# The delta rule's levels as products that swap halves of partitions and tiles, into two banks, with the turned factor made anew at each level

## The edit

At each level the kernel no longer keeps XT. It computes E X and, as a product with the unit matrix, the turned X, both from XX; ScalarE copies both (1024 elements per partition) in one instruction; one product then gives the update of XX. The two tiles of a group and the two halves of the partitions are swapped in each product: the block at partitions 64r of tile x goes to partitions 64x of bank r. So 16 products use all four pairs of a half of the rows and a half of the columns of TensorE, and lie in two banks. After the fourth level one more set of products turns XX, and ScalarE copies it to XT for the rest. GpSimd's adding of the unit matrix to XT is gone. The order strings of all engines are new as well. `FOUR` is ((0, 0), (1, 1), (0, 1), (1, 0)), and was there before.

```diff
@@ -395,9 +396,9 @@
         self.rn = m("rn", 8 * NT)[:, :]
         self.AT = m("AT", 512)[:, :]
         self.MT = m("MT", 512)[:, :]
-        self.XXT = m("XXT", 1024)[:, :]
-        self.XX, self.XT = self.XXT[:, 0:512], self.XXT[:, 512:1024]
-        self.PP = m("PP", 512)[:, :]
+        self.XX = m("XX", 512)[:, :]
+        self.PX = m("PX", 1024)[:, :]
+        self.PP, self.XT0, self.XT = self.PX[:, 0:512], self.PX[:, 512:1024], self.PX[:, 0:512]
         self.ET = m("ET", 512)[:, :]
 
 
@@ -636,6 +637,21 @@
                 i = e.matmul(dst[r, n * a:n * a + n], left[r, 64 * a:64 * a + 64], right[r, 0:n] if shared else right[r, n * a:n * a + n], True, True)
             return i
 
+        def blocks4(ap, a=0, b=64):
+
+            return ap.rearrange("p (x h s) -> p x h s", x=2, h=4)[:, :, :, a:b]
+
+        def pe_swapped(e, s, left, right, at=0):
+
+
+
+            for h in range(4):
+                for r, x in FOUR:
+                    k = slice(64 * r, 64 * r + 64)
+                    i = e.matmul(ps(s, r)[64 * x:64 * x + 64, at + 64 * h:at + 64 * h + 64], left[k, x, h, :],
+                                 c("unit")[k] if right is None else right[k, x, h, :], True, True)
+            return i
+
         def pe_delta(e, s, G):
             B = DB[s]
             yield
@@ -682,22 +698,23 @@
             i.then_inc(*sig.inc(G, "d_kk"))
             yield
             e.wait_ge(*sig.at(G, "d_x0"))
-            pe_blocks(e, ps(s, 0), B.XT, c("unit"), 64, True).then_inc(*sig.inc(G, "d_x0T"))
+            pe_blocks(e, ps(s, 0), B.XT0, c("unit"), 64, True).then_inc(*sig.inc(G, "d_x0T"))
+            yield
+            XX4, PX4 = blocks4(B.XX), B.PX.rearrange("p (x a h s) -> p x a h s", x=2, a=2, h=4)
             yield
             for lv in range(4):
                 e.wait_ge(*sig.at(G, "d_ak", lv))
                 e.wait_ge(*sig.at(G, "d_xx", lv))
-                pe_blocks(e, ps(s, 1), B.ET, B.XX, 64).then_inc(*sig.inc(G, "d_pps", lv))
+                pe_swapped(e, s, blocks4(B.ET), XX4)
+                pe_swapped(e, s, XX4, None, 256).then_inc(*sig.inc(G, "d_pps", lv))
                 yield
                 e.wait_ge(*sig.at(G, "d_pp", lv))
-                if lv == 0:
-                    e.wait_ge(*sig.at(G, "d_xtP"))
-                if lv < 3:
-                    pe_blocks(e, ps(s, 0), B.XT, B.PP, 64)
-                    yield
-                pe_blocks(e, ps(s, 1 if lv < 3 else 0), B.PP, B.XT, 64).then_inc(*sig.inc(G, "d_xps", lv))
-                yield
-            e.wait_ge(*sig.at(G, "d_xtD"))
+                pe_swapped(e, s, PX4[:, :, 1], PX4[:, :, 0]).then_inc(*sig.inc(G, "d_xps", lv))
+                yield
+            e.wait_ge(*sig.at(G, "d_xx", 4))
+            pe_blocks(e, ps(s, 0), B.XX, c("unit"), 64, True).then_inc(*sig.inc(G, "d_xtT"))
+            yield
+            e.wait_ge(*sig.at(G, "d_xtA"))
             pe_blocks(e, ps(s, 1), B.XT, B.bv.rearrange("p t n -> p (t n)"), 48).then_inc(*sig.inc(G, "d_ups", 0))
             yield
             e.wait_ge(*sig.at(G, "d_u", 0))
@@ -781,8 +798,11 @@
             yield
             for lv in range(4):
                 e.wait_ge(*sig.at(G, "d_pps", lv))
-                e.activation(B.PP, ps(s, 1), ACT.Copy).then_inc(*sig.inc(G, "d_pp", lv))
-                yield
+                e.activation(v3(B.PX, 2), PSt[:, 2 * s:2 * s + 2, :], ACT.Copy).then_inc(*sig.inc(G, "d_pp", lv))
+                yield
+            e.wait_ge(*sig.at(G, "d_xtT"))
+            e.activation(B.XT, ps(s, 0), ACT.Copy).then_inc(*sig.inc(G, "d_xtA"))
+            yield
             for it in range(2):
                 e.wait_ge(*sig.at(G, "d_ups", it))
                 e.activation(B.UU, ps(s, 1)[:, 0:NT * 192], ACT.Copy).then_inc(*sig.inc(G, "d_u", it))
@@ -876,17 +896,14 @@
             e.tensor_tensor(v3(B.MT, n8), kk[:, :, 1, :], v3(B.ET, n8), ALU.mult).then_inc(*sig.inc(G, "d_at"))
             yield
             e.wait_ge(*sig.at(G, "d_at"))
-            e.tensor_tensor(v3(B.XT, n8), v3(B.AT, n8), bc(c("nm0"), 1, n8), ALU.mult).then_inc(*sig.inc(G, "d_x0"))
+            e.tensor_tensor(v3(B.XT0, n8), v3(B.AT, n8), bc(c("nm0"), 1, n8), ALU.mult).then_inc(*sig.inc(G, "d_x0"))
             yield
             e.wait_ge(*sig.at(G, "d_x0T"))
             e.tensor_tensor(v3(B.XX, n8), v3(ps(s, 0), n8), bc(c("unit"), 1, n8), ALU.add).then_inc(*sig.inc(G, "d_xx", 0))
             yield
             for lv in range(4):
                 e.wait_ge(*sig.at(G, "d_xps", lv))
-                if lv < 3:
-                    e.tensor_tensor(B.XXT, two, B.XXT, ALU.add).then_inc(*sig.inc(G, "d_xx", lv + 1))
-                else:
-                    e.tensor_tensor(B.XT, ps(s, 0), B.XT, ALU.add).then_inc(*sig.inc(G, "d_xtD"))
+                e.tensor_tensor(v3(B.XX, 2), PSt[:, 2 * s:2 * s + 2, 0:256], v3(B.XX, 2), ALU.add).then_inc(*sig.inc(G, "d_xx", lv + 1))
                 yield
             e.wait_ge(*sig.at(G, "d_rps"))
             e.tensor_tensor(B.RR, ps(s, 0)[:, 0:NT * 192], B.bv.rearrange("p t n -> p (t n)"), ALU.add).then_inc(*sig.inc(G, "d_rr"))
@@ -946,9 +963,6 @@
             n8 = 4 * NT
             e.wait_ge(*sig.at(G, "d_at"))
             e.tensor_tensor(v3(B.ET, n8), v3(B.AT, n8), bc(c("nm1"), 1, n8), ALU.mult).then_inc(*sig.inc(G, "d_ak", 0))
-            yield
-            e.wait_ge(*sig.at(G, "d_x0T"))
-            e.tensor_tensor(v3(B.XT, n8), v3(B.XT, n8), bc(c("unit"), 1, n8), ALU.add).then_inc(*sig.inc(G, "d_xtP"))
             yield
             for lv in range(4):
                 mask = ("nm2", "nm3", "nm4", "nn")[lv]
```

More of the change, by code:

```diff
@@ L85 @@
         "pool":
-            "rstd.d d_edge d_sq d_kb d_ak.0 d_xtP d_ak.1 d_mm d_ak.2 d_ak.3 d_ak.4 d_osq d_orn vz.x rstd.x m_yrstd m_x1 rstd.a0 m_xb.0 a_mk.0.0 a_mk.0.1 "
+            "rstd.d d_edge d_sq d_kb d_ak.0 d_ak.1 d_mm d_ak.2 d_ak.3 d_ak.4 d_osq d_orn vz.x rstd.x m_yrstd m_x1 rstd.a0 m_xb.0 a_mk.0.0 a_mk.0.1 "
             "a_mk.1.0 a_mk.1.1 rstd.b0 m_xr.0 rstd.mid m_x3 rstd.a1 m_xb.1 rstd.b1 m_xr.1 m_xi rstd.t",
@@ L168 @@
[L168 to L171, removed]
@@ L183 @@
-        "dve":
[L184 to L192, removed]
@@ L193 @@
-        "pool":
[L194 to L198, removed]
+            "110032231131330002223103102200001111001100333301103221220130120310201220120102102010123312132103203200032132132131213230303030210121220100321003030332"
@@ new lines @@
+            "021122110121001031202202212311231021310320100221231231133203303200312012121200000133032012301131230011230013201303223112201102120132003213103100312213"
+            "203233002311132303202212133133232223100100222030323033002011103331010103031022110221301201203022123121020120120012121332133223232120130111330032032322"
+            "203003100130110321303231223112031010012122012323202331121103011202201021132131203302321201201120331303003101130130113012013203302032013023011212321231"
+            "030313010012112003231233110000131122322333233230102123223233332223111122201003103031303112312133001013010313010101032212312010202002202133233121302302"
@@ new lines @@
+            "001102332323223232021031300310231231222300300130031101101211303003330102021211201301302230103221231210120233033033022321023210021003301203321302320011"
+            "001310310312230201221032031123221000033122301001332332303013123111223232313211323112120020032230132221332022333000012311120331010301101301012201220102"
+            "102112210201200331320132312322321331031110320320320321231300300320023202310312100000130311332112103212012303003311321122223231233032313032200122123023"
+            "1331231020030201223010310313132002100221103211310232310223212033233132311312312212332332301321210301312323231023",
@@ new lines @@
+        "act":
+            "133022101131330002223131003121003222321000110011031322330321201200120102010132110032000321121113232300303021201022210103301333010202110220110212320121"
+            "212312301232020013321312130330320012122100300310330120112130200011321303321212211001200232313130001122323233000231311030200222133013310320221101021221"
+            "032323311022110333210223032102301230301233310020003123121313223211201110300223222000301013011023131201220130230211212033121233321102120200211113230332"
+            "021201233011303001011313030110313203020310223011221223130330100111220320031113030102211322333023313010201122233013311322200112220103333021233322120130"
+            "313201231032233131020330023113111230000022322320210310031220120223130011300310112010330133103102212013220300223131211233020332020332203100231301030321"
+            "023221100001130313312020122001123221310002332013003332023030103111223232330111230011212020321313322210212213331102123122033123032201330120231020133001"
+            "200013321312211311100320203201203100332202220031301001010133333121210212030013122331123232233120332230223010323131100230022201301031331002010211221301"
+            "213223230123323312113312322123333203010212113323321023",
@@ new lines @@
```

(87 more changed lines are left out.)

25 lines of the change are left out of this document (removed), and 13 rows, old and new, of the table STEPS.

## The program it belongs to

```python
def step(S, inp):
    qt, kt, vt, bt, gt = inp
    S = S * jnp.exp(gt)[..., None, None]
    u = bt[..., None] * (vt - jnp.einsum('bhk,bhkv->bhv', kt, S))
    S = S + jnp.einsum('bhk,bhv->bhkv', kt, u)
    ot = jnp.einsum('bhk,bhkv->bhv', qt, S)
    return (S, ot)
_, o = jax.lax.scan(step, S0, (qT, kT, vT, bT, gT))
```

## Baseline

| | before |
|---|---|
| median of 3 executions | 2369.84 us (2367.78 to 2382.06) |
| the profiled execution, its own time | 2368.65 us |
| its span | 2366.8 us |
| TensorE products busy | 2017.6 us (85%) |
| TensorE weight loads busy | 1681.2 us (71%) |
| VectorE busy | 1704.2 us (72%) |
| ScalarE busy | 1203.9 us (51%) |
| GpSimd busy | 1166.3 us (49%) |
| chain that ended last | PE 52%, DVE 25%, POOL 10%, issue 7%, ACT 4% |

### Profiler output for the unedited kernel

The page is one execution under the profiler, slowest core; times in us unless marked ns, Lnnn a source line. Parts: engine busy times, 40 slices in busy tenths (PEclk is TensorE's granted clock), DMA queues, the critical chain, the costliest instruction groups (busy, mean ns, idle before and its releaser), DMA issues.

```text
span 2366.8 us, 64773 instructions
## 1 busy us (share of the span) xinstructions
PE 2017.6 (85%) x25996; PEld 1681.2 (71%) x25996; DVE 1704.2 (72%) x4619; ACT 1203.9 (51%) x2802; POOL 1166.3 (49%) x1408
## 2 busy tenths in 40 slices
PE   5999989899899998998989685994888897997981
PEld 3976768777687776876767464993677786886981
DVE  6688787887878878888778984224888888874232
ACT  5356775466744677446755342552433342443540
POOL 3674346752367533675245543445554513214476
PEclk7999999999999999999999896997998998998996
DMA  3000000000000000000000018992001000117993
GB/s 139 4 7 1 2 1 4 5 3 2 2 4 5 3 2 1 4 5 3 2 37 2 20 40 216 347 351 79 22 17 28 14 8 16 35 37 240 351 336 94
DMA packets 98044, 147.33 MB, mean 62 GB/s; under 512 B 32016, under 2 KB 72464, under 8 KB 97488
## 3 DMA queue, kind: packets, MB, share of 16 engines
q1 hardware_dynamic: 88656, 124.55, 15.6%
q0 software_dynamic: 9088, 18.63, 3.0%
HBM read 126.55 MB, written 16.58 MB: 60 GB/s over the span
## 4 chain that ended last, share of the span: by engine, by line
PE 52%; DVE 25%; POOL 10%; issue 7%; ACT 4%; DMA 2%; SPq 0%; POOLq 0%; DVEq 0%; ACTq 0%
PE PS L636 5%; PE PS L2016 5%; PE PS L2000 5%; PE PS L1519 4%; PE PS L1525 4%; POOL GOT L1667 3%; PE PS L1023 3%; PE PS L988 2%; DVE mx L1017 2%; PE PS L1088 2%; DVE P L1019 2%; PE PS L1038 2%; DVE zo L612 2%; PE PS L1087 2%; PE PS L1119 2%
## 5 line engine op out<-in xcount | busy, mean ns | idle before, releaser
L2029 ACT ACTIVATE wh<-PS,we 128x128 f32<-128x128 f32 x624 | 176.4, 372 | 203.6 <-PE PS L2000 202.9
L1913 POOL DMA_INDIRECT wx<-x,INV x156 | 149.2, 956 | 179.5 <-PE PS L2007 136.1
L1017 DVE TENSOR_REDUCE mx<-PS 128x8 f32<-128x512 f32 x256 | 176.6, 690 | 36.7 <-PE PS L999 24.7
L616 POOL TENSOR_TENSOR xrs<-xrs,Cs 128x2 f32<-128x2 f32 x112 | 80.4, 717 | 234.4 <-DVE xrs L608 232.6
L2016 PE MATMUL PS<-we,wh 128*128 128x128 f32 x1248 | 172.1, 280 | 22.0 <-DVE wxT L2046 20.9
L2000 PE MATMUL PS<-wxT,we 128*128 128x128 f32 x1248 | 169.7, 283 | 22.1 <-issue 11.4
L1019 DVE TENSOR_TENSOR P<-PS,mx 128x512 f32<-128x512 f32 x256 | 176.9, 691 | 8.9
L1540 ACT ACTIVATE eh<-PS 128x256 f32<-128x256 f32 x256 | 96.8, 384 | 160.2 <-PE PS L1519 155.9
L2016 PEld LDWEIGHTS PS<-we,wh 128*128 128x128 f32 x1248 | 155.7, 193 | 28.4 <-DVE wxT L2046 26.7
L1023 PE MATMUL PS<-Cs,P 128*128 128x128 f32 x1024 | 157.0, 284 | 22.1 <-ACT P L1413 12.9
L2000 PEld LDWEIGHTS PS<-wxT,we 128*128 128x128 f32 x1248 | 157.0, 199 | 24.0 <-issue 12.2
(11 more groups left out here) (349 smaller groups left out, 5613.4 us busy)
## 6 DMA issues: line engine op xcount, KB each, us to landing
we<-in_wf SPq DMA_DIRECT2D x78, 578.0 KB, 6.1
we<-in_wl SPq DMA_DIRECT2D x78, 578.0 KB, 6.5
yf<-wy SPq DMA_DIRECT2D x78, 64.0 KB, 5.7
ys<-wy SPq DMA_DIRECT2D x78, 64.0 KB, 6.4
x<-X SPq DMA_DIRECT2D x32, 128.0 KB, 2.1
R<-in_wa SPq DMA_DIRECT2D x1, 3072.0 KB, 14.9
wx<-x,INV POOLq DMA_INDIRECT x156, 5.8
X<-in_x SPq DMA_DIRECT2D x4, 512.0 KB, 15.0
```

What stands on the lines that cost most here:

```text
L1017: e.tensor_reduce(A.mx[r], S3, AX, ALU.max).then_inc(*o.inc())
L1913: e.indirect_dma_start(out=WB[s].x[n_ % 2], out_offset=None, in_=x1[half_of(q)], in_offset=bass.IndirectOffsetOnAxis(ap=INV[half_of(q)][:, ...
L2029: i = e.activation(B.h[:, 128 * f:128 * f + 128], ps(s, 1)[:, 128 * f:128 * f + 128], ACT.Relu, bias=w[:, 512 + f:513 + f])
```

## Measured

Faster: a run takes 1.0% less time than it did.

| | before | after |
|---|---|---|
| median | 2375.95 us (4 runs, 2367.78 to 2386.01) | 2354.64 us (4 runs, 2346.72 to 2358.82) |
| ratio | | 0.9895, 95% interval 0.986 to 0.9931 |
| span of the profiled execution | 2366.8 us | 2355.6 us |
| TensorE products busy | 2017.6 us | 1975.5 us |
| VectorE busy | 1704.2 us | 1670.2 us |

What follows compares the result with a forecast made beforehand. The prediction took TensorE to set the pace in the delta rule's stretch (busy 178.6 of 200 us); about +20 us from its work less about 12 for VectorE gave +8 us, so 2378 us, range 2330 to 2405.

Steps and rivals of the forecast that it cites:

- whatever streams: In the delta rule's level products on TensorE: a set of 16 products costs about 0.93 us, with 48 or 64 columns.
- four quadrants don't lower it: In the level products: a set in four quadrants still costs about 0.93 us, some 29 ns per record.
- the supposed floor of the engine: On TensorE: each record costs some 29 ns, whatever columns stream and however many quadrants are used.
- Forecast +30 us: TensorE's level products: 2 more sets in 16 groups, 32 x 0.93 = +30 us of work, about +20 counted as time.
- The other side that the prediction named: TensorE's level products: four quadrants halve the 29 ns; -58 us of work, about 2325 us; faster by over 1% had 0.22.
- Forecast -24 us of its work: VectorE's 48 level adds go from 1024 to 512 elements: about -24 us of work, about 12 us of time.
- forecast +42: ScalarE's 64 copies go from 512 to 1024 elements and 16 are added: some +42 us, mostly in its idle time.
- The forecast of +8 us: Whole kernel: about +20 us for TensorE, less about 12 for VectorE, gives +8 us.

## Review

### Why the prediction was wrong

The main cause of the measured outcome: the level products now run in all four quadrants of TensorE at once, and a set of 16 of them (32 records, since each fp32 product shows as two) is followed by the next after 0.51 us in place of 0.93. With the same new levels, copies, additions and order of work, but the products in the old two quadrants, the kernel took 2396.01 us (1.0074 of the kernel before, 1.0045 to 1.0102), and with four 2354.64 us (0.9895, 0.986 to 0.9931). That one difference is about 42 us, and decides between slower and faster.

**The step that failed.** The prediction (2378 us, slightly slower, range 2330 to 2405) had the sign wrong; the time lies inside its range. It read from the trace that a set costs 0.93 us "whatever streams" and that "four quadrants don't lower it". The readings were right: 48 and 64 columns in two quadrants took the same 0.92 and 0.94 us, and a score product in four quadrants with 128 columns took 1.03. The conclusion was not. That columns don't matter shows only that a record's time isn't set by its columns; it doesn't show that the whole engine handles one record at a time. A run with idle sets put in settled it: 64 records took about 3.7 us in one quadrant, 1.8 in two and 0.95 in four. With 32, 48 or 64 columns the busy time of four quadrants was alike (10.2, 10.0 and 9.4 us for 512 records). A record holds its own quadrant for about 58 ns, and 58 / 2 = 29 ns was the supposed floor of the engine.

The score product seemed to bear the floor out. Its 1.03 us were measured up to a product of another kind, before which sets of 64 columns in two quadrants took 1.03 us too. As it ran in four quadrants, that makes 1.03 us x 4 / 32 = 129 ns of a quadrant per record at most, about twice the 58 ns. So its twice as many columns must have cost what its twice as many quadrants gave; this is worked out from that row, and no run varied the columns above 64.

The Trainium skill, page "TensorEngine Tiling (Array Packing)", section "Key Properties", says that different tiles of the array can load weights and multiply in parallel; the trace agrees, with 0.51 us for 0.93. Its section "Instruction Overhead" says that a product with one column takes as long as one with 60; the trace agrees as far as it goes, as 32 columns cost as much as 64.

**TensorE's work.** Forecast +30 us; in busy time the level products and the last turn (the set that turns X after the fourth level) fell from 202.2 to 159.0 us, -43 us. The number of sets was counted rightly (13 a group for 11); with 12 at 0.51 and one at 0.93 they are 7.1 us a group for 10.2. The other side that the prediction named, "the 29 ns floor belongs to a quadrant's own turn", with -58 us of work and 2325 us, had the mechanism right. Its time was too low by 30 us: it put the work too low by 15 and turned 45 of the 58 us into time, where the kernel, with VectorE's relief besides, gained 21.

**VectorE.** Forecast -24 us of its work, measured 70.3 to 46.5 us, -23.8. That was right in size, and it was taken for 12 us of time. With 29.9 us of VectorE's work put back ahead of the additions of three levels, the kernel took 2377.41 us, 0.9993 of the kernel before, so it lost 0.98% or about 23 us (some 13 to 33 by the two intervals); with 37.8 us put back it took 2389.16 us and lost 1.5%, about 35 us. So VectorE's relief was rather undervalued. Whether this is VectorE's load as a whole or the length of a level's own chain these two runs don't separate: the instructions put back lengthened both, and brought a wait each. One more run bears on it. With the changed kernel's products issued one pair of quadrants after the other, a set lasted 0.98 us in place of 0.69, which lengthens a group's chain by at least 8 x 0.29 = 2.3 us, against 3 x 0.62 = 1.9 us for the 29.9 us put back; the kernel took 2359.73 us, 5 more. That points to VectorE's load, but weakly: the intervals of the two ratios allow up to some 16 us, and this run's granted clock was the higher one (0.938 for 0.935).

**What a microsecond of either engine costs.** All products in two quadrants made TensorE busy 66.9 us more in all (2042.4 for 1975.5) and cost 42 us. VectorE's put-back instructions made it busy 29.0 and 36.9 us more (1699.2 and 1707.1 for 1670.2) and cost 23 and 35. That looks as if VectorE's time were the dearer, but it isn't shown, for the granted clock differed as well. Its mean was 0.935 in the changed kernel's executions, 0.938 with all products in two quadrants, 0.931 and 0.929 with VectorE's work put back. Over 19 executions of the kernel before it ran from 0.930 to 0.940, and a straight line through them falls by about 18 us for each 0.010. By this estimate some 7 of the 23 us and 11 of the 35 went with a lower clock, and the 42 us would be some 48 at an equal one: then a microsecond of VectorE's work cost 0.55 to 0.65 us and one of TensorE's about 0.7, which is no clear difference. Why the clock was lower with VectorE's work put back wasn't tried.

**ScalarE and GpSimd.** The copies took 65.2 us for 38.1, and 16 of 595 ns are new: +37 us, forecast +42. What they cost in time was not measured alone. GpSimd's masked addition of 20.7 us is gone; it wasn't tried alone either.

**The order of work.** The prediction left it out. With the old products in the new order strings the kernel took 2411.2 us, 1.0129 (1.0085 to 1.0174) of the kernel before, so the order isn't the gain by itself; it suits the shorter products. For the same reason part of the 0.7% by which the two-quadrant form is slower than the kernel before may be strings that don't fit it. Its comparison with the changed kernel has the same strings on both sides, but those favour the four quadrants, so a part of the 42 us can be the fit. How the changed levels would do in the old order wasn't measured.

**The sum.** Under the new order of work the old levels took 1.0129 of the kernel before, the new form in two quadrants 1.0074 (-0.55%, barely clear of noise: VectorE's halved additions against two sets more a group and longer copies), and in four quadrants 0.9895 (-1.8%). Both parts were needed: without the four quadrants 1.0074, without VectorE's relief 0.9993. The forecast of +8 us comes near the two-quadrant form, which measured +17; as the order of work was left out of it, that is partly luck.

### What to carry to other kernels

When small products with few rows and columns cost the same whatever they stream, ask which resource the constant belongs to: count records per quadrant of the array, not per engine, before calling it a floor of the engine. Blocks of 64 x 64 that lie on the diagonal use half the array; swapping halves so that outputs cross to the other half of the partitions and to a second bank uses all of it. And where four interleaved chains keep two engines busy for over 80% of the time, count what the second one gives up as well: 23.8 us less of VectorE's work was here as needed for the gain as the four quadrants. Before comparing what two engines' microseconds cost, compare the granted clocks of the runs.

### What the runs showed of the hardware that was not expected

- A 64 x 64 fp32 record holds its quadrant for about 58 ns with 32, 48 or 64 columns; two quadrants give one in 28 to 29 ns, four one in 15 (0.95 us for 64). Pairs that share rows (17.2 us for 512 records), share columns (18.3) or neither (18.2) are alike.
- Records of different quadrants can start out of the order in which the program issues them. With all products of one pair of quadrants issued ahead of those of the other, the next set's first records started at 67.45 us and this one's last at 67.62. So a set was followed by another of its kind after 0.59 us in place of 0.51, but by another kind of product only after 0.90 in place of 0.58.
- A VectorE maximum of SBUF with itself took 623 ns for 320 elements per partition and 787 for 512; the addition that follows it, with one operand in PSUM, took 691 for 512.
- With 29.9 us of VectorE's work put in, TensorE's granted clock between 300 and 600 us was 0.94 in place of 0.98, a mean over its two levels (2.4 and 1.2 GHz).
